# Norm statistics of X taken in the stage that writes X, for seven of eight layers

## What was changed

`bn_stats` moved from the reader of X to its writers.

`raw` becomes one tile for the whole program. `norm_statistics` runs `bn_stats` only in a0, whose X comes from memory. In each later layer it starts with the chain. The 16 `bn_stats` of a layer are issued instead by the layer before: in the attention's steps, two steps after the batch's own (with one more step at the end for the last batch); in f2 after each add of two batches; in f0 after the sums of each batch; in f1 two batches behind. Each waits for the semaphore that the write of X raises on the same engine. f3 is followed by no norm and takes none.

```diff
-def norm_statistics(nc, layer, X, mean, rstd, scale, loads, zeros=(), ones=(), bias_load=None):
+def norm_statistics(nc, layer, X, raw, mean, rstd, scale, loads, zeros=(), ones=(), bias_load=None, fresh=False):
...
             def _(dve):
-                with dve.Fori(0, B // 8) as j:
-                    for k in range(8):
-                        nc.vector.bn_stats(out=row(raw, 8 * j + k), in_=row(X, 8 * j + k)).then_inc(halves, 1)
-                dve.wait_ge(halves, B)
+                if fresh:
+                    with dve.Fori(0, B // 8) as j:
+                        for k in range(8):
+                            nc.vector.bn_stats(out=row(raw, 8 * j + k), in_=row(X, 8 * j + k)).then_inc(halves, 1)
+                    dve.wait_ge(halves, B)
...
# attention, DVE's step i
                     ahead, now, out = inside(i, 2), inside(i, 1), inside(i, -1)
+                    if inside(i, -2):
+                        dve.wait_ge(resid_done, i - 1)
+                        nc.vector.bn_stats(out=row(raw, i - 2), in_=row(X, i - 2)).then_inc(measured, 1)
                     if now:
                         add_bias(0)
                         add_bias(1)
...
                 body(dve, run)
+                run(LAST + 2, 1)
...
# add_product, with measure=True in f2 only
+                        if measure:
+                            dve.wait_ge(added, G // 2 * i + k + 1)
+                            for x in (b, b + 1):
+                                nc.vector.bn_stats(out=row(raw, x), in_=row(X, x)).then_inc(measured, 1)
...
# collect, the branch of f0
+                def measure(b):
+                    dve.wait_ge(added, K * (b + 1))
+                    nc.vector.bn_stats(out=row(raw, b), in_=row(X, b)).then_inc(measured, 1)
...
                             sums(NB * k + u, u)
                             take_index(NB * k + NB + u, u)
+                            measure(NB * k + u)
                     for u in range(NB):
                         sums(B - NB + u, u)
+                        measure(B - NB + u)
                     return
...
# quantized_ffn, last stage
                 for i in range(2, B):
                     add(i - 2)
                     integers(i)
+                    measure(i - 2)
                 add(B - 2)
                 add(B - 1)
+                measure(B - 2)
+                measure(B - 1)
...
+        raw = stack.enter_context(nc.sbuf_tensor("raw", [P, B, 6], F32))
```

More of the change, by code:

```diff
@@ L109, in _ @@
                 pool.wait_ge(made, 2)
-def norm_statistics(nc, layer, X, mean, rstd, scale, loads, zeros=(), ones=(), bias_load=None):
+def norm_statistics(nc, layer, X, raw, mean, rstd, scale, loads, zeros=(), ones=(), bias_load=None, fresh=False):
     with ExitStack() as stack:
         m = Pool(nc, stack, layer + "_stats")
-        raw = m.sb("raw", [P, B, 6])
         t = [m.sb(f"t{k}", [P, B]) for k in range(5)]
@@ L173, in _, with attention @@
                 nc.scalar.activation(t[2][:, :], t[1][:, :], ACT.Sqrt).then_inc(root_ready, 1)
-def attention(nc, layer, X, ident, below, ctx, ctxT, scale, mask_kind, mask=None, wq=None, bq=None, bv=None, wo=None, bo=None, experts_ahead=None):
+def attention(nc, layer, X, raw, ident, below, ctx, ctxT, scale, mask_kind, mask=None, wq=None, bq=None, bv=None, wo=None, bo=None, experts_ahead=None, fresh=False):
     proj = wq is not None
@@ L223, in attention @@
                       (mask_q[:, :], mask[1])]
-        norm_statistics(nc, layer, X, mean, rstd, 1.0 if proj else scale, loads, zeros, ones)
+        norm_statistics(nc, layer, X, raw, mean, rstd, 1.0 if proj else scale, loads, zeros, ones, fresh=fresh)
         PS = stack.enter_context(nc.psum_tensor(f"{layer}_ps", [P, 8, 512], F32))
@@ L240, in attention @@
         pT_done, pT_copied, av_done, inverted, normed = (m.sem(n) for n in ("pT_done", "pT_copied", "av_done", "inverted", "normed"))
-        bo_added, resid_done = m.sem("bo_added"), m.sem("resid_done")
+        bo_added, resid_done, measured = m.sem("bo_added"), m.sem("resid_done"), m.sem("measured")
         oT_copied, back_done = m.sem("oT_copied"), m.sem("back_done")
@@ L575, in _, with norm_and_product @@
                 sp.wait_ge(stored, 16)
-def norm_and_product(nc, layer, X, ident, mean, rstd, small, logits, XT=None, base=None, small_bias=None, base_bias=None, rows_out=None):
+def norm_and_product(nc, layer, X, raw, ident, mean, rstd, small, logits, XT=None, base=None, small_bias=None, base_bias=None, rows_out=None):
     N = small.shape[2]
@@ L710, in _, with add_product @@
                 body(pe, run)
-def add_product(nc, layer, X, ident, coef, rows, K):
+def add_product(nc, layer, X, raw, ident, coef, rows, K, measure=False):
     G = 4
@@ L719, in add_product @@
         PS = stack.enter_context(nc.psum_tensor(f"{layer}_ap_ps", [P, 8, 512], F32))
-        cleared, staged, t_done, t_copied, r_done, added = (m.sem(n) for n in ("cleared", "staged", "t_done", "t_copied", "r_done", "added"))
+        cleared, staged, t_done, t_copied, r_done, added, measured = (
+            m.sem(n) for n in ("cleared", "staged", "t_done", "t_copied", "r_done", "added", "measured"))
         with nc.Block() as block:
@@ L1386, in _, with collect @@
                 body(pe, run, (mybir.EngineType.PE, -2))
-def collect(nc, layer, X, ident, gathered, rows, slot, share, K, weights=None):
+def collect(nc, layer, X, raw, ident, gathered, rows, slot, share, K, weights=None):
     NB = 8 // K
@@ L1394, in collect @@
         index, turn, y = m.sb("index", [P, NB, K], I32), m.sb("turn", [P, B]), m.sb("y", [P, NB, K, D])
-        index_ready, added = m.sem("index_ready"), m.sem("added")
+        index_ready, added, measured = m.sem("index_ready"), m.sem("added"), m.sem("measured")
         if weights is not None:
@@ L1472, in _, with mixture @@
                     sums(B - NB + u, u)
-def mixture(nc, layer, X, ident, below, gathered, router, router_bias, b2, weights, shared_blob, E, F, K, gated, later=None):
+def mixture(nc, layer, X, raw, ident, below, gathered, router, router_bias, b2, weights, shared_blob, E, F, K, gated, later=None):
     w_in_sb, bias, w_out_sb, weights_in = weights
@@ L1510, in mixture @@
                 loads.append((rb[:, :], router_bias.partition_broadcast(P)))
-            norm_statistics(nc, layer, X, mean, rstd, 1.0, loads, bias_load=(bias_sb, bias, bias_in))
-            norm_and_product(nc, layer, X, ident, mean, rstd, rw, logits, XT=XT, small_bias=rb, rows_out=rows_in)
+            norm_statistics(nc, layer, X, raw, mean, rstd, 1.0, loads, bias_load=(bias_sb, bias, bias_in))
+            norm_and_product(nc, layer, X, raw, ident, mean, rstd, rw, logits, XT=XT, small_bias=rb, rows_out=rows_in)
             if gated:
@@ L1516, in mixture @@
                 route_top2(nc, layer, logits, combine, chosen, share, E)
-            add_product(nc, layer, X, ident, combine, b2_sb, rows)
+            add_product(nc, layer, X, raw, ident, combine, b2_sb, rows)
             assign_slots(nc, layer, combine, chosen, slot, token, tile_expert, below, ident, E, K, TILES)
@@ L1522, in mixture, with lora @@
                        ident, E, F, gated, TILES)
-        collect(nc, layer, X, ident, gathered[0:4], rows_out, slot, share, K, rounding)
-def lora(nc, layer, X, ident, small, small_bias, base, base_bias, loraB, E, R, scaling):
+        collect(nc, layer, X, raw, ident, gathered[0:4], rows_out, slot, share, K, rounding)
+def lora(nc, layer, X, raw, ident, small, small_bias, base, base_bias, loraB, E, R, scaling):
     with ExitStack() as stack:
@@ L1540, in lora @@
                  (lb[:, :], loraB.rearrange("e r n -> (e r) n"))]
-        norm_statistics(nc, layer, X, mean, rstd, 1.0, loads, zeros=[smb[:, :]])
-        norm_and_product(nc, layer, X, ident, mean, rstd, sm, both, base=bs, small_bias=smb, base_bias=bsb)
+        norm_statistics(nc, layer, X, raw, mean, rstd, 1.0, loads, zeros=[smb[:, :]])
+        norm_and_product(nc, layer, X, raw, ident, mean, rstd, sm, both, base=bs, small_bias=smb, base_bias=bsb)
         chain, act_ready, e_ready = m.sem("chain"), m.sem("act_ready"), m.sem("e_ready")
@@ L1560, in _ @@
                                                  gate[:, :, :], spread(both[:, :, E + r], E), ALU.mult))
-        add_product(nc, layer, X, ident, outer, lb, E * R)
+        add_product(nc, layer, X, raw, ident, outer, lb, E * R, measure=True)
 QMAX = 32767.0
@@ L1682, in whole, with quantized_ffn @@
     return t.bitcast(mybir.dt.int16).rearrange("p (n h) -> p n h", h=2)[:, :, 0]
-def quantized_ffn(nc, layer, X, ident, wT, F, context):
+def quantized_ffn(nc, layer, X, raw, ident, wT, F, context):
     FT = F // P
@@ L1703, in quantized_ffn @@
         magic, unmagic = m.sb("magic", [P, 1]), m.sb("unmagic", [P, 1])
-        norm_statistics(nc, layer, X, mean, rstd, 1.0, [], zeros=[], ones=[])
+        norm_statistics(nc, layer, X, raw, mean, rstd, 1.0, [], zeros=[], ones=[])
```

(22 more changed lines are left out.)

## The computation

```python
x = x + _L0_xattn_ref(ctx_1024, ctx_1024, _layernorm(x, axis=-1), mask_Bx1xSxS2_ik1, L0_xattn_W_out, L0_xattn_b_out)
x = x + _L0_ffn_ref(_layernorm(x, axis=-1), ...)      # 8 experts, top 2
x = x + _L1_xattn_ref(_layernorm(x, axis=-1), ...)    # causal, inverted mask
x = x + _L1_ffn_ref(_layernorm(x, axis=-1), ...)      # quantized
x = x + _L2_xattn_ref(_layernorm(x, axis=-1), ...)    # causal, projected
x = x + _L2_ffn_ref(_layernorm(x, axis=-1), ...)      # base product and LoRA
x = x + _L3_xattn_ref(_layernorm(x, axis=-1), ...)    # projected, key mask
x = x + _L3_ffn_ref(_layernorm(x, axis=-1), ...)      # 32 experts, top 4, and shared
```

## Where the time went without the edit

| what | value |
|---|---|
| time, median of 3 runs (lowest to highest) | 1735.9 us (1725.68 to 1735.99) |
| the profiled execution: its time, the span of its core, granted TensorE clock | 1737.61 us, 1735.9 us, 0.812 |
| busy over the span: PE, DVE, ACT, POOL | 70%, 57%, 40%, 38% |
| `bn_stats`: 128 operations, 0.41 us of duration each, busy in all | 42.8 us |
| wait of DVE for `f_ap_ps` before the add of L734, 24 times | 41.8 us |
| wait of DVE for `f_ps` before the add of L1948, 16 times | 29.1 us |
| wait of DVE for gathered rows before L1451, 25 times | 60.4 us |
| a1: first operation of the block, last load issued, end of the chain on DVE | 482.74, 484.65, 491.29 us |
| a2: the same | 838.24, 841.67, 846.76 us |
| f2: first load issued, last load issued | 986.47, 989.14 us |
| f0: load of the biases (2048 KB) issued, time to landing | 151.05 us, 8.8 us |
| f3: load of the biases (4096 KB) issued, time to landing | 1234.08 us, 12.5 us |

### One profiled run, no edit

One profiled execution on the slowest core, in us unless ns is written; L12 is line 12 of the kernel. 1 busy time (PEld: TensorE's weight loads), 2 busy tenths in 40 slices (PEclk: granted clock), 3 DMA queues, 4 the chain that ended last, 5 costly groups with the idle time before them and its releaser, 6 DMA issues. The chain is left out here.

```text
span 1735.9 us, 32213 instructions
## 1 busy us (share of the span) xinstructions
PE 1215.1 (70%) x8039; PEld 860.4 (50%) x8041; DVE 995.7 (57%) x2406; ACT 700.6 (40%) x1369; POOL 655.4 (38%) x832
## 2 busy tenths in 40 slices
PE   2995539997738849868599676699435288898500
PEld 1664526775525524336477464477333156777400
DVE  4884353333659953994488623688455745555433
ACT  2883104432338845673288401488210013333200
POOL 2771023221827700310277310477100006555375
PEclk9996559999869979978699855699655599989855
DMA  4332022222711110020111000444200004435333
GB/s 127 117 129 74 25 78 63 64 63 73 209 36 42 31 56 0 0 86 18 39 37 36 18 0 4 143 144 139 118 30 1 18 1 128 133 115 128 99 101 121
DMA packets 107975, 123.31 MB, mean 71 GB/s; under 512 B 19219, under 2 KB 94844, under 8 KB 106492
## 3 DMA queue, kind: packets, MB, share of 16 engines
q1 hardware_dynamic: 96476, 85.71, 15.6%
q0 software_dynamic: 11136, 30.42, 6.7%
q10 hardware_dynamic: 288, 6.29, 0.9%
HBM read 89.85 MB, written 32.51 MB: 70 GB/s over the span
## 5 line engine op out<-in xcount | busy, mean ns | idle before, releaser
L349 POOL TENSOR_TENSOR a_t<-a_t,a_mx 128x512 f32<-128x512 f32 x256 | 267.2, 1050 | 118.8 <-DVE a_mx L367 110.6
L361 DVE TENSOR_TENSOR a_t<-a_ps,a_bias 128x512 f32<-128x512 f32 x256 | 169.5, 683 | 78.5 <-PE a_ps L489 71.3
L1374 PE MATMUL f_re_ps<-f_w_in,f_re_xT 128*128 x544 | 187.9, 470 | 0.0
L505 PE MATMUL a_ps<-ident,a_p 128*128 128x128 f32 x1024 | 170.6, 290 | 19.2 <-ACT a_p L441 10.6
L433 ACT ACTIVATE a_pT<-a_ps 128x512 f32<-128x512 f32 x256 | 152.5, 596 | 48.4 <-PE a_ps L505 47.7
L367 DVE TENSOR_REDUCE a_mx<-a_t 128x4 f32<-128x512 f32 x256 | 170.1, 676 | 0.0
L441 ACT ACTIVATE a_p<-a_t 128x512 f32<-128x512 f32 x256 | 160.1, 627 | 24.8 <-POOL a_t L349 24.7
L1257 POOL DMA_INDIRECT f_re_xg<-f_rows_in,f_re_index x136 | 131.4, 966 | 57.3 <-issue 57.0
L505 PEld LDWEIGHTS a_ps<-ident,a_p 128*128 128x128 f32 x1024 | 110.2, 144 | 84.1 <-issue 71.0
L1308 DVE TENSOR_TENSOR f_re_hin<-f_re_ps,f_bias 128x256 f32<-128x256 f32 (+1 forms) x136 | 68.4, 503 | 120.6 <-PE f_re_ps L1374 115.6
L1383 PE MATMUL f_re_ps<-f_w_out,f_re_hT 128*128 x512 | 135.4, 386 | 0.0
(11 more groups left out here) (298 smaller groups left out, 2278.0 us busy)
## 6 DMA issues: line engine op xcount, KB each, us to landing
f_rows_out<-f_re_y SPq DMA_DIRECT2D x136, 128.0 KB, 1.7
f_w_out<-in_L_w SPq DMA_DIRECT2D x16, 512.0 KB, 5.6
f_w_in<-in_L_w SPq DMA_DIRECT2D x8, 1024.0 KB, 5.0
a_kM<-in_ctxT SPq DMA_DIRECT2D x256, 16.0 KB, 1.7
a_vraw<-in_ctx SPq DMA_DIRECT2D x32, 128.0 KB, 2.1
f_w_in<-in_L_w SPq DMA_DIRECT2D x8, 512.0 KB, 4.0
f_rows_in<-f_np_xn SPq DMA_DIRECT2D x16, 256.0 KB, 2.1
a_kM<-a_KT SPq DMA_DIRECT2D x256, 16.0 KB, 1.7
```

The costliest lines, as they stand in the source:

```text
L349: nc.gpsimd.tensor_tensor(tc_, tc_, mx[:, c, :].unsqueeze(2).to_broadcast([P, T4, P]), ALU.subtract)\
L361: nc.vector.tensor_tensor(t_sb[:, c, :].rearrange("p (t s) -> p t s", t=T4), ps_s[:, c, :].rearrange("p (t s) -> p t s", t=T4), b.unsqueez ...
L505: last = nc.tensor.transpose(ps_t[turned_in(u, c)][:, t * P:(t + 1) * P], p_sb[:, c, t * P:(t + 1) * P], ident[:, :])
L1374: last = nc.tensor.matmul(PS[:, 2 + u, 0:FG], xT[:, u, d, :], w_in[:, one(expert(1)), d, :].rearrange("p o n -> p (o n)"), start=(d == 0), ...
```

## On the chip

The edit hardly moved the run time (-0.38%).

| | before | changed |
|---|---|---|
| time, median (lowest to highest) | 1733.1 us (1725.7 to 1736.0), 12 executions | 1724.6 us (1720.1 to 1732.6), 12 executions |
| ratio, 95% interval | 1 | 0.9962 (0.9944 to 0.9981) |
| same pair again, in another call | 1733.7 us (1726.7 to 1739.6), 15 executions | 1727.4 us (1721.8 to 1731.7), 10 executions; 0.9967 (0.9949 to 0.9984) |
| span of the profiled execution, granted clock | 1735.9 us, 0.812 | 1719.9 us, 0.822 |

The kernel is faster by 0.3 to 0.4%, 6 to 9 us. Against the earlier trace rows stand these rows of the changed kernel's timeline, DVE, with the beginnings of a1, f1, f0, a3 and f3. For a1 and f1 the chain's last operation and the first of the next block are shown, for the others the latter alone.

What follows compares the result with a forecast made beforehand. Loads were taken to end most layer beginnings, so shorter VectorE work saves only 13 us; 8 us returned in a1's steps and at layers' ends leave 5 us of gain: 1731 us, range 1718 to 1743.

Steps and rivals of the forecast that it cites:

- 8 us given back: Whole program: moved statistics cost 4 us over a1's steps and 4 us at the layers' ends, against 13 us saved.
- The loads bound the gain: Seven layer beginnings: shorter VectorE work saves only until the block's loads land, 13 us in sum; f1, without loads, saves 5.4.
- a1's steps pay, the other attentions' don't: Attention steps: about 0.3 us per step exposed in a1, 4 us in all; a0, a2, a3 absorb 0.41 us in idle time.
- The strongest way to a slower kernel: Loops of a0, a2, a3 don't absorb the operation: 0.4 us in 42 steps, 17 us more, making 1748 us.
- The layers' ends: Each layer's end: last bn_stats exposed, 0.5 us in the four attentions and f0, 0.8 in f1 and f2, 4 us in all.

## Review

### Why the prediction was right

The prediction said 1731 us, 5 us of gain from 13 us saved and 8 us given back, and that the time would stay within 1%. Measured were 8.5 and 6.3 us of gain (ratios 0.9962 and 0.9967). The main cause is what it named. At seven layer beginnings VectorE no longer takes its 5.3 us of statistics, but all of these blocks except f1's, which loads nothing, now end with their loads instead. So the seven together got shorter by 14.3 and 13.3 us in two pairs of traces and not by 37 us. With no statistics taken in these layers at all, which leaves the later norms without their own, the kernel was 12.1 us faster than before, near the 13.8 us by which its seven beginnings were shorter.

**The loads bound the gain: right.** Forecast were 3.5 us in a1, 1.5 in a2, 2.8 in f2, 5.4 in f1 and nothing in f0, a3 and f3. The traces show 3.6, 1.9, 2.7, 5.7, and 0.8 in f0 (means of two pairs); a3 grew by 1.0 us and f3 changed by less than 0.3. That the sum of 13 us fits the measured 13.8 so well is in part luck, since f0's gain and a3's loss, neither of them forecast, nearly cancel. With the statistics put back at the beginnings of f0, a3 and f3, and not taken by the layers in front of them, the kernel took 0.9972 of the time of the kernel before, against 0.9962 and 0.9967. In a3, 5.32 us of VectorE's work came back and the beginning lasted 12.84 us instead of 12.92 and 12.62.

The method was to take the last load's issue, add a landing time read from other loads, and compare that with the end of VectorE's chain. In a1 it gave 487.8 against 491.3 us. The changed kernel's traces bear the method out: in a1, a2 and f2 the next block starts 1.11 to 1.12 us behind the landing of the last load in one trace and in the other. In a1 that load has 2 KB, was issued last and took 3.0 us to land. The Trainium skill, DMA: Bandwidth & Descriptors, "Anatomy of one DMA — SWDGE (gpsimd) path", states that a transfer has a fixed part of about 2.0 us besides its bytes; the loads here go by another path, and the smallest times from issue to landing in these blocks were 1.8 to 1.9 us, for f2's first two loads, which is near that figure.

**a1's steps pay, the other attentions' don't: right.** Forecast were 0.3 us in each of a1's steps, 4 us in all, and nothing in a0, a2 and a3, where VectorE had about 1 us of idle time in a step. a1's steps went from 6.61 to 6.87 us, and its pipeline from 125.9 and 125.8 to 131.1 and 130.0 us; 1.4 us of the growth in the first pair are TensorE's clock, so about 4 us are the change's. With a1's statistics alone moved back to f1's beginning a1's pipeline took 125.6 us, and f1's beginning 9.74 us instead of 4.07: that one move gained 5.7 us and paid about 4. The prediction took a1's idle time for 0 to 0.40 us in a step; the trace before has 0.08 to 0.58 us. a3's steps stayed at 7.48 and 7.60 us with idle time down from 0.98 to 0.41 us. The strongest way to a slower kernel, that the loops of a0, a2 and a3 would not absorb the operation and cost 17 us, did not come.

**The layers' ends: over-sized.** This is the term that missed. Forecast were 0.5 us for each attention and f0 and 0.8 us for f1 and f2, 4 us in all. From VectorE's last write of X to its first operation in the next layer the traces show 0.23 us more behind each of the four attentions, 0.44 behind f1, 0.55 behind f2, and 0.06 less behind f0: 4 x 0.23 + 0.44 + 0.55 - 0.06 = 1.9 us. The error was to add an operation's whole duration, 0.43 us in the trace, to the end. The wait in front of the next layer's first operation was itself shorter behind it: behind an attention 2.28 us instead of 2.51.

The sum with measured terms is 13.8 - 4.5 - 1.9 = 7.4 us (4.7 us is a1's mean growth in the traces, of which 0.2 stand among the ends), between the two timed gains. Without the 1.4 us of clock in one of the two traces the a1 term is 3.8 and the sum 8.1 us, between them too.

**What the sum left out: TensorE's clock.** The profiled pair differed by 16.0 us, and 7.2 of them were in f2, in a part whose 208 matmuls are the same. Neither the shorter beginning nor the added statistics make it: a second trace of the kernel before had 81.4 us there instead of 85.3, a second one of the changed kernel 80.4 instead of 78.2, and a variant with the statistics at both ends of each layer, so with f2's beginning as long as before, had 73.3. In all eight traces this part less TensorE's busy time is 22.9 to 23.1 us without the writers' statistics and 23.7 to 23.8 with them. f2's eight matmuls of a base product take 3.76 us where the granted clock is 0.50 and 1.97 us where it is 1.00. The Trainium skill, TensorE: Matmul & The Clock Gate, "What's actually happening", gives two levels of this clock, 1.2 and 2.4 GHz, set by how busy the array has been of late; the two durations agree, at a ratio of 1.9. Whether the changed kernel meets the fast level a little more often as such is open. Both traces of the kernel before have a longer f2 than all six of the changed kernel and its variants. The median of the mean granted clock is 0.816 over 38 executions of the kernel before and 0.820 over 22 of the changed one. By an estimate from the traces, 14 us less at the 0.50 of the beginnings alone raise it to nearly 0.819; the 0.001 that remains would be worth 2 us at most.

**Left open.** The variant with statistics at both ends took 1744.0 us, 12 us above the kernel before, where its profiled parts add up to some 7 us; five of its six executions ran at a lower mean granted clock than the profiled one, three of them at 0.812, below all 23 of the kernel before beside them, and what put them there was not found. The variant with a1's statistics moved back was timed at a ratio of 0.9985 (0.9964 to 1.0006), 3 to 4 us above the changed kernel, where a1's pipeline and f1's beginning together differ by 0.2 to 1.2 us. Its interval overlaps the changed kernel's. Its one trace is 4 to 7 us longer than the changed kernel's outside f2, most of it behind a1 in f1, a2 and f3, where the code is the changed kernel's; whether that is scatter is not shown. And a3's beginning is 12.6 to 13.1 us long in every variant of the changed kernel, with or without statistics in it, against 11.7 and 11.9 us before: its 1024 KB mask took 7.1 to 7.6 us to land instead of 6.7 to 6.9, and the next block started 1.57 us behind the landing instead of 1.11. What slows both was not tried.

### What to carry to other kernels

Work that stands alone at a stage's beginning is worth only the distance to the next thing that ends the stage: read the last load's issue and landing, and the idle time behind the engine's last operation. Where that idle time exceeds what the meeting of the engines takes (1.2 us here), something else ends the stage and the engine's work there is free, so it can stay. Moved work is free again only where the receiving loop waits on another engine in each step; where the same engine is the limit, as in a1, the move returns most of what it gained, here 4 of 5.7 us.

### What the runs showed of the hardware

Two profiled executions of one kernel differed by 4 us in an 80 us stretch with identical work, through TensorE's granted clock alone (0.58 and 0.63), and the same stretch ranged from 73.3 to 85.3 us over the variants. Of a difference of 16 us between two single profiles 6 to 9 us were here the timed effect. Before a stretch is credited to a change, TensorE's busy time for the same matmul count should be compared: 62.5 and 54.4 us for 208 matmuls said at once that the clock had moved.

Between VectorE's write of X and the bn_stats that depends on it there were 0.26 and 0.14 us of idle time in turn in the steps of the attention's loop, and 0.03 to 0.04 us in the four steps behind the loop, with the same wait in the code. So the dependence alone does not cost the 0.26 us; what in the loop does is not shown.
